# A selective scan spread over whole blocks, with its neighbours' preparation and ending beside it

## The chip, the cores and the metric

The kernel runs on one core of one Trainium2 chip. The metric is the device time of one execution in microseconds (us); the median of several runs counts. A NeuronCore has TensorE (PE, matrix products into PSUM, eight banks of 512 fp32 columns by 128 partitions), VectorE (DVE), ScalarE (ACT, activation functions from loadable tables), GpSimd (POOL) and the queue of SyncE (SP), which issues the DMAs here. Each engine works through its own program in order and waits on semaphores.

## The reference

Eight images of 192 channels by 48 x 48 pixels pass four layers, all in fp32:

```
L0: xz = x W_in;  u = silu(depthwise_conv3x3(xin) + b)          # 384 channels
    dt, B, C = split(u W_xp);  delta = softplus(dt W_dt + b_dt)
    h_t = exp(delta_t A) h_{t-1} + delta_t u_t B_t   (16 states) # over 2304 pixels
    y = h C + D u;  y = layer_norm(y) g + b;  y = y * silu(z)
    x = x + instance_norm(fuse(y W_out))
L1: x = causal_conv3x3(x, weights made from the mean of x)
L2: x = x + ifft2(mlp(fft2(layer_norm(x))));  x = x + mlp(layer_norm(x))
L3: x = x + proj(gelu(window_product(layer_norm(x))));  x = x + mlp(layer_norm(x))
```

## The kernel before

**Pieces.** Layer 0 of an image is cut into six pieces of 384 pixels (8 rows). A piece has three stages. `prepare` (line 427): input product, convolution (two of the three groups of 128 channels on VectorE with 18 instructions, the third on TensorE; all three on VectorE in pieces 1 and 4), SiLU, the small products, softplus, `delta*u`; B and C go to DRAM (`d["bc"]`). `scan` (571): 24 steps of two states for one channel group; a step is a product with B (L614), two recurrences (L631) and a product with C (L619) on VectorE, exponentials on ScalarE in groups of four, for two steps each (L604), a copy of the state on GpSimd (L644) and the sum over states on TensorE (L652) in the piece's three PSUM banks. B and C come back over all partitions by DMA (L587), two states at a time. `finish` (659): `y`, its layer norm, the gate, the output product, the store.

**Blocks.** Image 0's layer 0 comes first and alone (`setup_and_layer_0`), already with three stages of neighbouring pieces side by side. Then a loop of seven turns does layers 1 to 3 of image b beside layer 0 of image b+1, in six blocks (`later_layers`, 1532): piece j lies beside a part of the later layers:

- block 0: instance norm and causal convolution, the turn to token-major form, rows (layer norm and row transform), 2 of 13 frequency chunks
- block 1: 8 chunks (12 steps each: TensorE, GELU on ScalarE, TensorE; VectorE copies a finished chunk)
- block 2: 3 chunks, inverse rows, a layer norm, 2 of 6 units of the channel MLP
- block 3: 4 MLP units, a layer norm with a store, the window transform (VectorE), the products
- block 4: 752 small products of the corrections
- block 5: projection, layer norm, 6 MLP units

The last image's layers 1 to 3 end the program, without a piece beside them.

**What sets the order.** Every stage is a set of generators, one for each engine, which yield a due place between 0 and 1 before each step. `together` opens a block and merges all generators of an engine by due place into one program; `in_sequence(shares, ...)` puts stages one behind the other, with shares as their parts of the block (the first share is a lead, the last a tail), and between two stages lets **every** engine drain, count up one semaphore and wait until all have:

```
yield starts[n + 1]
eng.drain().then_inc(through, 1)
eng.wait_ge(through, len(names) * (n + 1))
```

So such a change of stage is a barrier for all that runs in the block (a wait with the line L166 in the profile; L175 is the end of a block). `SHARES` (1524) gives for each block the shares of the later layers and of the piece: in block 2 the piece is prepared in the first 15.9% of the due places, scanned to 63.8% and finished to 89.7%, while the later stages change at 58.4, 72.0, 80.8 and 89.3%. In the blocks with pieces the later layers use PSUM banks 0 to 4 in turn, the piece banks 5 to 7.

Of the kernel before, what the change touches and what calls it, by code (L numbers as in the profile page):

```python
# [128 lines left out]
class Core:  # L129
# [41 lines left out]

    def together(self, *stages):
# [26 lines left out]
    def even(self):  # L199

        if self.parity:
# [7 lines left out]
             w2=[48, 4, C], b2=[96, 2, 4], fc1b=[128, 1], fc2v=[128, 2], fc2b=[1, 1],  # L209
             m1=[96, 2, FF], m1b=[128, NF], m2=[128, NF, C], rows=[96, 5, C], lnv=[96, 6, 2], signs=[96, 16, 16], f1=[96, 2, FF], f1b=[128, NF],  # L210
# [131 lines left out]
def setup_sedenion(k):  # L342
# [6 lines left out]
    prod = ar[0:96, 17920:18176].rearrange("p (k j) -> p k j", k=16)  # L349

    def sync(sp):
        yield 0
        sp.dma_start(ws, d["wsed"]).then_inc(loaded, 16)
        yield .4
        sp.wait_ge(w_ready, 1)
        sp.dma_start(d["w_minus"], ws2).then_inc(stored, 16)
        yield .95
        sp.wait_ge(w_ready, 2)
        sp.dma_start(d["w_hat"], ws).then_inc(stored, 16)
        yield 1  # L360
        sp.wait_ge(stored, 32)

    def vector(dve):
# [5 lines left out]
        for mo in range(2):  # L369
# [3 lines left out]
            link(nc.vector.tensor_tensor(prod, k.t["signs"][:], v, ALU.mult))  # L373
# [23 lines left out]
    def tensor(pe):  # L397
        for mo in range(2):
            for j in range(16):
                yield .25  # L400
                if mo == 0 and j == 0:
                    pe.wait_ge(loaded, 16)
# [11 lines left out]
class PieceMemory:  # L414

    def __init__(self, loads_ahead, conv_shared, **parts):  # L420
        self.loads_ahead, self.conv_shared = loads_ahead, conv_shared
        self.x, self.u, self.delta, self.du, self.bc, self.banks = (parts[n] for n in ("x", "u", "delta", "du", "bc", "banks"))
        self.y, self.rstd, self.sz, self.tot, self.fo = (parts[n] for n in ("y", "rstd", "sz", "tot", "fo"))
        self.next = None


def prepare(k, b, j, mem):
# [3 lines left out]
    (loaded, kept_rows, border, in_mm, copied, conv, conv_pe, u_done, xp_mm, xp_done, dt_mm, soft, bc_out,  # L431
     delta) = k.sems(14)
    n_dve = ND - 1 if mem.conv_shared else ND
# [5 lines left out]
    bank = mem.banks  # L439
    dt_bank = [bank[(m + 1) % 3] for m in range(ND)]  # L440
# [25 lines left out]
    def tensor(pe):  # L466
        yield .02
        if mem.loads_ahead == 0 or j == 0:
            pe.wait_ge(loaded, 16)
        for m in range(ND):  # L470
            for kc in range(2):
                last = nc.tensor.matmul(bank[m][:, 0:n_tok], k.t["w_in"][:, kc, m * 128:m * 128 + 128],
                                        mem.x[:, kc, off:off + n_tok], start=kc == 0, stop=kc == 1)
            last.then_inc(in_mm, 1)

        for tap in range(9 if mem.conv_shared else 0):
            yield .12 + .3 * tap / 9
            if tap == 0:
                pe.wait_ge(copied, ND)
                if j in (0, NT - 1):  # L480
                    pe.wait_ge(border, 4 if j == 0 else 1)
            dy, dx = divmod(tap, 3)
            last = nc.tensor.matmul(bank[ND - 1][:, 0:TT].rearrange("p (r c) -> p r c", c=W), k.conv_diag[:, tap, :],
# [3 lines left out]
        yield .6  # L487
        for m in range(ND):
            pe.wait_ge(copied, m + 1)
            pe.wait_ge(u_done, min(ND, m + 1 + ND - n_dve))  # L490
            last = nc.tensor.matmul(bank[0][0:R + 2 * NS, 0:TT], k.t["w_xp"][:, m, :], mem.u[:, m, :],
                                    start=m == 0, stop=m == ND - 1)
        last.then_inc(xp_mm, 1)
        yield .65
        pe.wait_ge(xp_done, 1)
        for m in range(ND):
# [1238 lines left out]
```

## Time and profile before

| | us |
|---|---|
| median of 3 runs (lowest, highest) | 10675.05 (10657.68, 10682.98) |
| the profiled execution, its span | 10669.16, 10667.4 |
| busy PE, DVE, ACT, POOL | 7890.3, 7154.9, 4620.8, 909.2 |
| mean granted TensorE clock | 0.858 |
| image 0's layer 0 and set-up | 0 to 875 |
| seven turns of the loop | 1286.9 to 1292.8 each |
| last image's layers 1 to 3 | 763.1 |

Busy times are a share of the span in which an engine has an instruction in hand; no engine is busy throughout. A row of the stretches below has the bounds (us from the span's start), the length, busy time and number of instructions of PE, of its weight loads (PEld), of DVE, ACT and POOL, and then the granted TensorE clock as a part of full speed, the busy share of the DMA engines and the GB/s they moved. A fp32 matrix product is two TensorE instructions in the profile.

### The profile page before, as it was taken

Reading aid. Unit: us, or ns where it says so; the run is one execution under the profiler, and the core shown is the slowest. Engines: PE = TensorE matmul, PEld = TensorE weight load, DVE = VectorE, ACT = ScalarE, POOL = GpSimd, SP = SyncE. Lnnn points to the kernel's source line nnn. Section 1 sums busy time; section 2 is a strip of 40 time slices with the busy share of each in tenths; the row PEclk is TensorE's granted clock in tenths of the full one; section 3 lists DMA queues with packets and bytes.
Section 4 is the critical chain, followed back from the end, with each engine's and each line's share of the span. In section 5 each row is a group of like instructions: output and inputs, shape, how many; then the busy total and the mean of one; then the engine's idle time right before and its main releaser. Section 6 shows DMA issues by size and latency. Waiting matters only on the chain. (4 is left out here: it accounts for less than half of the span.)

```text
span 10667.4 us, 85212 instructions
## 1 busy us (share of the span) xinstructions
PE 7890.3 (74%) x29504; PEld 4989.2 (47%) x29504; DVE 7154.9 (67%) x10607; ACT 4620.8 (43%) x7285; POOL 909.2 (9%) x1262
## 2 busy tenths in 40 slices
PE   4665876858778587776778687786877868778678
PEld 2222445634456344553446444464445634456457
DVE  6997567766686776767666676667667775577232
ACT  2443643446424473245633455334643446434321
POOL 1110000100000010000100010000100100001000
PEclk6877988979889898888988889888998989879889
DMA  2112112121121111121111121112111121121110
GB/s 81 58 58 63 33 41 61 45 58 44 38 60 47 48 57 34 52 53 53 51 42 44 53 59 40 52 42 59 44 41 51 53 65 33 41 58 47 32 31 21
DMA packets 194902, 517.82 MB, mean 49 GB/s; under 512 B 15966, under 2 KB 74986, under 8 KB 188666
## 3 DMA queue, kind: packets, MB, share of 16 engines
q1 hardware_dynamic: 194458, 512.17, 17.6%
q8 instruction: 246, 4.03, 0.2%
q14 instruction: 198, 1.62, 0.1%
HBM read 434.25 MB, written 77.86 MB: 48 GB/s over the span
## 5 line engine op out<-in xcount | busy, mean ns | idle before, releaser
L652 PE MATMUL psum<-scan_work,ident 128*128 128x384 f32 x4608 | 2008.7, 564 | 1215.9 <-DVE scan_work L619 1213.9
L631 DVE TENSOR_TENSOR_SCAN scan_work<-decay,state,scan_work 128x384 f32<-128x384 f32 x2304 | 2211.3, 1001 | 1.8
L652 PEld LDWEIGHTS psum<-scan_work,ident 128*128 128x128 f32 x4608 | 894.9, 210 | 2108.0 <-DVE scan_work L619 1506.4
L604 ACT ACTIVATE decay<-delta,A 128x384 f32<-128x384 f32 x2160 | 1141.2, 603 | 710.5 <-DVE scan_work L631 637.6
L644 POOL COPY state<-scan_work 128x2 f32<-128x2 f32 x1152 | 879.2, 763 | 6551.7 <-DVE scan_work L631 6551.7
L614 DVE TENSOR_TENSOR scan_work<-delta_u,b_and_c 128x768 f32<-128x768 f32 x1080 | 1009.8, 935 | 430.7 <-DMA b_and_c<-bc_scratch 419.6
L619 DVE TENSOR_TENSOR scan_work<-scan_work,b_and_c 128x768 f32<-128x768 f32 x1152 | 1100.7, 955 | 82.1 <-POOL state L644 10.8
L1200 PE MATMUL psum<-arena,fc_idft 128*96 128x368 f32 (+1 forms) x2400 | 977.4, 491 | 129.2 <-ACT arena L1210 128.6
L1210 ACT ACTIVATE arena<-psum,fc1b 128x368 f32<-128x368 f32 (+1 forms) x1200 | 654.7, 566 | 792.6 <-PE psum L1186 766.7
L1186 PE MATMUL psum<-arena,dft_fc 96*128 96x368 f32 (+1 forms) x2400 | 969.4, 489 | 20.6 <-SPq L166 8.8
L1436 PE MATMUL psum<-arena 96*96 96x144 f32 x6016 | 819.5, 295 | 125.0 <-PEq L175 124.4
L1436 PEld LDWEIGHTS psum<-arena 96*96 96x96 f32 x6016 | 796.5, 170 | 205.3 <-issue 177.6
L1186 PEld LDWEIGHTS psum<-arena,dft_fc 96*128 96x128 f32 x2400 | 468.2, 197 | 375.9 <-issue 41.6
L1200 PEld LDWEIGHTS psum<-arena,fc_idft 128*96 128x96 f32 x2400 | 392.2, 167 | 503.8 <-ACT arena L1210 201.7
L1076 DVE TENSOR_TENSOR arena<-psum,arena 96x192 f32<-96x192 f32 x384 | 133.3, 347 | 616.2 <-PE psum L1050 616.1
L1037 PE MATMUL psum<-arena,m 96*128 96x384 f32 x1152 | 446.4, 543 | 47.4 <-DVEq L166 34.2
L548 DVE SCALAR_TENSOR_TENSOR u<-conv_in,conv_w,u 128x384 f32<-128x384 f32 x832 | 453.4, 606 | 0.1
L1037 PE MATMUL psum<-arena,f 96*128 96x384 f32 x1152 | 424.2, 514 | 32.7 <-DVEq L166 27.8
L604 ACT ACT_TABLE_LOAD x317 | 406.7, 1283 | 28.9 <-PEq L175 19.9
L1050 PE MATMUL psum<-m,arena 128*96 128x192 f32 x2304 | 402.7, 331 | 11.9 <-DVEq L166 11.9
L1050 PEld LDWEIGHTS psum<-m,arena 128*96 128x96 f32 x2304 | 380.9, 166 | 50.0 <-issue 21.2
L1050 PE MATMUL psum<-f,arena 128*96 128x192 f32 x2304 | 395.1, 326 | 8.7 <-DVE arena L1076 8.7
(200 smaller groups left out, 9222.5 us busy)
## 6 DMA issues: line engine op xcount, KB each, us to landing
b_and_c<-bc_scratch SPq DMA_DIRECT2D x384, 768.0 KB, 5.3
arena<-w_hat_scratch SPq DMA_DIRECT2D x8, 2304.0 KB, 12.9
arena<-w_minus_scratch SPq DMA_DIRECT2D x40, 432.0 KB, 4.1
arena<-fused_scratch SPq DMA_DIRECT2D x8, 1728.0 KB
arena<-in_x SPq DMA_DIRECT2D x8, 1728.0 KB
spec_in_scratch<-arena SPq DMA_DIRECT2D x48, 288.0 KB, 3.7
arena<-spec_out_scratch SPq DMA_DIRECT2D x16, 864.0 KB, 10.0
residual_scratch<-arena SPq DMA_DIRECT2D x8, 1728.0 KB, 7.8
```

The source lines that it names most:

```text
L604: nc.scalar.activation(k.a[:, n % (2 * ND), sub, :], mem.delta[:, m, :], ACT.Exp, scale=k.A[:, at:at + 1]).then_inc(decay, 1)
L614: nc.vector.tensor_tensor(k.hw[:, n % 3, :, :], mem.du[:, m, :].unsqueeze(1).to_broadcast([128, 2, TT]), k.bc[:, p % 2, 0, :, :], ALU.mult ...
L619: nc.vector.tensor_tensor(k.hw[:, n % 3, :, :], k.hw[:, n % 3, :, :], k.bc[:, (n // ND) % 2, 1, :, :], ALU.mult).then_inc(times_c, 1)
L631: nc.vector.tensor_tensor_scan(k.hw[:, n % 3, sub, :], k.a[:, n % (2 * ND), sub, :], k.hw[:, n % 3, sub, :], k.state[:, at:at + 1], ALU.mu ...
L644: nc.gpsimd.tensor_copy(k.state[:, m * NS + 2 * p:m * NS + 2 * p + 2], k.hw[:, n % 3, :, TT - 1]).then_inc(kept, 1)
L652: last = nc.tensor.matmul(mem.banks[m][:, 0:TT], k.t["ident"][:], k.hw[:, n % 3, sub, :], start=p == 0 and sub == 0, stop=p == NS // 2 - 1 ...
L1037: last = nc.tensor.matmul(k.P[:, n % 3, 0:Q], t[w1][:, kc, m * 128:m * 128 + 128], src[:, kc, 4 * (begin + j):4 * (begin + j) + 4, :].rear ...
L1050: last = nc.tensor.matmul(k.P[0:96, 3 + n % 2, 0:C], k.hid[:, j % 2, m, w * 96:w * 96 + 96], t[w2][:, m, :], start=m == 0, stop=m == NF - 1)
L1186: nc.tensor.matmul(k.P[:, n % 3, 0:cols], k.G[:, s, g * 128:g * 128 + 128], k.Rb[:, c0:c0 + cols], start=True, stop=True).then_inc(hid_mm, 1)
L1200: nc.tensor.matmul(k.P[0:96, 3 + j % 2, 0:cols], k.V[:, s, g, :], k.fh[:, n % NB, 0:cols], start=(s == 0 and g == 0), stop=(s == ns - 1 an ...
L1210: nc.scalar.activation(k.fh[:, n % NB, 0:cols], k.P[:, n % 3, 0:cols], ACT.Gelu, bias=k.t["fc1b"][:, 0:1]).then_inc(gel, 1)
L1436: last = nc.tensor.matmul(k.P[0:96, n % 5, q * NW:q * NW + NW], k.wsed[:, kc, i ^ kk, mo * 96:mo * 96 + 96], k.cw[:, kc, i, :], start=m == ...
```

## The change

Pieces overlap in the loop as well. In the middle blocks 1 to 4, `scan(j)` has the whole block; beside it `prepare(j+1)` has the first half and `finish(j-1)` 45% after it, with one barrier between them. Block 0 prepares piece 0 in the first 15% and then scans it with `prepare(1)` beside it; block 5 scans piece 5 with `finish(4)` beside it up to 80%, then `finish(5)` follows. The shares of the later layers are as before. For this:

- u, delta and `delta*u` have two sets, x three; the next piece's x is loaded at the start of a block (`fetch`)
- a scan that is `begun` finds its first B and C and the exponentials of its first two steps done: the scan before made them at its end. The ring of exponentials shrinks from 6 steps to 4 (`DEEP`)
- `prepare` and `finish` share one PSUM bank in the loop (bank 4; image 0 has three), `bank_free` makes TensorE wait for what empties it; the later layers have banks 0 to 3 (MLP: two for the hidden layer where there were three; chunks: one accumulator where there were two)
- the convolution's third group is on TensorE in all pieces; `dt + b` for the softplus moves from VectorE to a ReLU on ScalarE; the sums over channel groups for mean and variance move from VectorE adds to TensorE; `y` is made at the end of the scan
- `w2` (layer 1) is loaded for each image, the signs table in its set-up; the DMA scratch is set to 1024

The diff, cut to its core:

```diff
+    def beside(self, *stages):
+        def program(name):
+            return lambda eng: merged([st[name](eng) for st in stages if name in st])
...
+def fetch(k, b, piece, loaded):
+    def sync(sp):
+        yield 0
+        load_piece(k, sp, b, piece.j, piece, loaded)
...
+def prepare(k, piece, work, loaded):
+    emptied = [(copied, m + 1) for m in range(ND)] + [(u_done, 1), (xp_done, 1)] + [(soft, 2 * m + 2) for m in range(ND)]
+    def bank_free(pe, use):
+        if use >= len(work):
+            pe.wait_ge(*emptied[use - len(work)])
     def sync(sp):
-        if mem.loads_ahead == 0 or j == 0:
-            yield 0
-            load_piece(k, sp, b, j, mem, loaded)
         yield .6
         sp.wait_ge(xp_done, 1)
-        sp.dma_start(mem.bc, k.xp[R:R + 2 * NS, :]).then_inc(bc_out, 16)
+        sp.dma_start(piece.bc, k.xp[R:R + 2 * NS, :]).then_inc(bc_out, 16)
...
+            nc.scalar.activation(piece.delta[:, m, :], dt, ACT.Abs, bias=v[:, DT_B, m:m + 1]).then_inc(soft, 1)
+            nc.scalar.activation(piece.du[:, m, :], dt, ACT.Relu, bias=v[:, DT_B, m:m + 1]).then_inc(soft, 1)
...
-            nc.vector.tensor_scalar(mem.du[:, m, :], dt_bank[m][:, 0:TT], v[:, DT_B, m:m + 1], None, ALU.add).then_inc(delta, 1)
...
+def scan(k, piece, before=None, following=None, begun=False):
+    DEEP = 2 * DG
+    given = AHEAD if begun else 0
     def sync(sp):
+        for p in range(1 if begun else 0, NS // 2):
...
+        if following is not None:
+            yield .985
+            sp.wait_ge(following.bc_out, 16)
+            sp.wait_ge(times_c, N - ND)
+            bc_load(sp, following, 0, bc_next)
     def scalar(act):
+        for g in range(given, N, DG):
             yield max(0, g - DG) / END
-            if g >= 2 * ND:
-                act.wait_ge(scanned, 2 * (g + DG - 2 * ND))
+            if g >= DEEP:
+                act.wait_ge(scanned, 2 * (g + DG - DEEP))
...
+        for m in range(ND):
+            yield (N + .6 + .3 * m) / END          # y, after the last step
...
+def finish(k, piece, work):
+    MEAN, VAR, Z, OUT = 0, 1, 2, 2 + ND
+    emptied = [(cent, ND), (root, 1)] + [(z_done, m + 1) for m in range(ND)] + [(out, 1), (out, 2)]
+        for m in range(ND):
+            last = nc.tensor.matmul(bank(MEAN)[:, 0:TT], k.ones[:], y[:, m, :], start=m == 0, stop=m == ND - 1)
-        nc.vector.tensor_tensor(tot, y3[:, 0, :], y3[:, 1, :], ALU.add).then_inc(ysum, 1)
-        nc.vector.tensor_tensor(tot, tot, y3[:, 2, :], ALU.add).then_inc(ysum, 1)
...
@@ instance_norm_and_conv, sync
         sp.dma_start(fused, k.d["fused"]).then_inc(loaded, 16)
+        sp.dma_start(k.w2, k.d["w2"]).then_inc(w2_in, 16)
         sp.dma_start(k.xres, k.d["x"][b].rearrange("(a p) n -> p a n", p=96)).then_inc(loaded, 16)
@@ frequencies (and in like manner banks n % 4 for n % 5, MLP n % 2 for n % 3)
-            if j >= 2 and s == 0 and g == 0:
-                pe.wait_ge(got, j - 1)
-            nc.tensor.matmul(k.P[0:96, 3 + j % 2, 0:cols], k.V[:, s, g, :], k.fh[:, n % NB, 0:cols],
+            if j >= 1 and s == 0 and g == 0:
+                pe.wait_ge(got, j)
+            nc.tensor.matmul(k.P[0:96, 3, 0:cols], k.V[:, s, g, :], k.fh[:, n % NB, 0:cols],
...
-SHARES = (((9.6, 23.3, 4.0, 17.5, 45.6, 0.0), (6.9, 29.1, 45.4, 15.2, 3.4)),
-          ((3.6, 96.4, 0.0), (1.1, 24.3, 47.2, 26.5, 0.9)),
...
+SHARES = (((9.6, 23.3, 4.0, 17.5, 45.6, 0.0), (15, 82, 3)),
+          ((3.6, 96.4, 0.0), ()),
...
+          ((0.0, 24.0, 10.4, 65.6, 0.0), (80, 19, 1)))
+def piece_streams(k, nxt, j, shares, work):
+    if j == 0:
+        return [fetch(k, nxt, piece, first), load,
+                k.in_sequence((0,) + shares[:2] + (shares[2],), start,
+                              k.beside(scan(k, piece, None, k.pieces[1]), k.in_sequence((0, 95, 5), then)))]
+    if j + 1 < NT:
+        return [load, scan(k, piece, k.pieces[j - 1], k.pieces[j + 1], begun=True), k.in_sequence((0, 50, 45, 5), coming, ended)]
+    return [k.in_sequence((0,) + shares[:2] + (shares[2],), k.beside(main, ended), finish(k, piece, work))]
...
-            side_by_side.append(k.in_sequence(
-                piece, *(prepare(k, nxt, j, k.beside[j]), scan(k, nxt, j, k.beside[j]), finish(k, j, k.beside[j]))))
+            side_by_side += piece_streams(k, nxt, j, piece, [k.P[:, 4, :]])
```

## Rows read from the trace of the kernel before

**Rows 1.** Stretches of the fourth turn, block 0: to the first barrier, the rest.

```profile
4747.50:4817.80 70.30, 22.67 (x62) 11.81 (x62) 41.59 (x52) 25.14 (x24) 0.92 (x7) 0.62 0.24 57
4817.80:4977.10 159.30, 100.16 (x292) 51.33 (x292) 130.08 (x199) 78.53 (x127) 17.16 (x24) 0.85 0.25 67
```

**Rows 2.** Stretches of the same turn: block 1, then block 4.

```profile
4977.10:5176.90 199.80, 177.60 (x532) 95.05 (x532) 121.45 (x153) 134.75 (x203) 19.05 (x25) 0.97 0.13 41
...
5644.10:5820.20 176.10, 153.89 (x900) 125.14 (x900) 122.90 (x157) 47.11 (x78) 19.52 (x25) 0.94 0.14 40
```

**Rows 3.** Stretches: blocks 2, 3, 5, each in two parts; last, the turn's sum.

```profile
5176.90:5303.30 126.40, 90.71 (x254) 45.09 (x254) 101.89 (x121) 84.08 (x117) 19.50 (x24) 0.95 0.19 56
5303.30:5397.30 94.00, 64.67 (x248) 43.61 (x249) 46.56 (x133) 23.23 (x40) 0.21 (x2) 0.82 0.12 25
5397.30:5547.50 150.20, 119.66 (x410) 75.66 (x410) 100.53 (x154) 65.61 (x99) 14.01 (x22) 0.88 0.15 45
5547.50:5644.10 96.60, 51.31 (x223) 35.99 (x221) 75.98 (x92) 20.93 (x51) 0.75 (x4) 0.68 0.27 71
...
5820.20:5876.50 56.30, 44.48 (x186) 31.19 (x186) 41.88 (x124) 28.92 (x62) 0.66 (x2) 0.79 0.14 33
5876.50:6034.40 157.90, 140.78 (x556) 98.15 (x556) 106.08 (x138) 79.29 (x118) 19.97 (x25) 0.95 0.19 53
sum 1286.90, PE 965.92 PEld 613.02 DVE 888.93 ACT 587.59 POOL 111.76; mean PE 96.59 PEld 61.30 DVE 88.89 ACT 58.76 POOL 11.18
```

**Rows 4.** Stretches: block 2's scan, an image-0 block, the last image's corrections.

```profile
5211.40:5307.20 95.80, 63.68 (x176) 31.20 (x176) 88.96 (x99) 61.43 (x85) 19.25 (x24) 0.95 0.22 69
441.50:563.90 122.40, 79.26 (x166) 36.14 (x166) 110.93 (x137) 51.74 (x82) 21.01 (x26) 0.76 0.20 57
10430.60:10526.00 95.40, 95.33 (x752) 95.13 (x752) 6.34 (x11) 0.00 (x0) 0.00 (x0) 0.97 0.00 1
```

**Rows 5.** The chain that ended last: start, us, what, number of instructions.

```profile
10594.05 7.74 PE psum L1037 x24
10601.79 7.80 PE psum L1050 x48
```

**Rows 6.** Groups of instructions: busy us, mean ns, idle before, releaser.

```profile
L548 DVE SCALAR_TENSOR_TENSOR u<-conv_in,conv_w,u 128x384 f32<-128x384 f32 x832 | 453.4, 606 | 0.1
...
L689 DVE RECIPROCAL decay<-decay 128x384 f32<-128x384 f32 x42 | 107.0, 2548 | 75.9 <-ACT decay L738 75.9
...
L552 DVE TENSOR_SCALAR delta_u<-psum,vec 128x384 f32<-128x384 f32 x135 | 80.9, 614 | 275.2 <-ACT delta L526 274.4
...
L675 DVE TENSOR_TENSOR decay<-decay 128x384 f32<-128x384 f32 x42 | 23.4, 558 | 1.5
```

**Rows 7.** Waits of the whole span: us in total, times, longest.

```profile
DVE scan_work L614 <- DMA b_and_c<-bc_scratch: 447.7, 48, 18.7
...
ACT b_and_c L747 <- PE psum L723: 222.4, 77, 10.2
```

**Rows 8.** Timeline of block 0: start, us, what, [idle before, releaser].

```profile
4748.43 1.36 SPq L771 DMA_DIRECT2D arena<-fused_scratch  x1
...
4751.55 7.33 PE L472 MATMUL psum<-x_piece,w_in 96*128 96x432 f32 x12 [7.82 <-DMA x_piece<-in_x]
...
4768.16 0.87 DVE L545 TENSOR_SCALAR u<-conv_in,conv_w,vec 128x384 f32<-128x384 f32 x2 [24.03 <-DMA arena<-in_x]
...
4801.76 0.48 ACT L521 ACTIVATE x_proj<-psum 44x384 f32<-44x384 f32 x1 [1.44 <-PE psum L491]
...
4809.52 8.21 DVE L825 SCALAR_TENSOR_TENSOR arena<-arena,tap_weights 96x1152 f32<-96x1152 f32 x4
```

**Rows 9.** Timeline of block 2: VectorE's first inverse-rows add.

```profile
5320.44 0.55 DVE L1289 TENSOR_TENSOR arena<-psum,arena 96x384 f32<-96x384 f32 x1 [10.34 <-PE psum L1281]
```

**Rows 10.** Table loads of the exponentials: the whole loop, then block 1 alone.

```profile
L604 ACT ACT_TABLE_LOAD x294 | 377.2, 1283 | 8.7
...
L604 ACT ACT_TABLE_LOAD x11 | 14.1, 1283 | 0.3
```

More of the change, by code:

```diff
@@ L487, in tensor @@
         yield .6
-        for m in range(ND):
[L489 to L496, printed above, removed]
-            nc.tensor.matmul(dt_bank[m][:, 0:TT], k.t["w_dt"][:, m * 128:m * 128 + 128], k.xp[0:R, :],
+        for n, m in enumerate((ND - 1, *range(n_dve))):
+            pe.wait_ge(u_done, n + 1)
+            if n == 0:
+                bank_free(pe, XP)
+            last = nc.tensor.matmul(bank(XP)[0:R + 2 * NS, 0:TT], k.t["w_xp"][:, m, :], piece.u[:, m, :],
+                                    start=n == 0, stop=n == ND - 1)
+        last.then_inc(xp_mm, 1)
+        for m in range(ND):
+            yield .66 + .04 * m
+            if m == 0:
+                pe.wait_ge(xp_done, 1)
+            bank_free(pe, DT + m)
+            nc.tensor.matmul(bank(DT + m)[:, 0:TT], k.t["w_dt"][:, m * 128:m * 128 + 128], k.xp[0:R, :],
                              start=True, stop=True).then_inc(dt_mm, 1)
@@ L637, in vector @@
             outputs(n)
+        for m in range(ND):
+            yield (N + .6 + .3 * m) / END
+            dve.wait_ge(summed, N - ND + m + 1)
+            if m == 0 and before is not None:
+                dve.wait_ge(before.out_mm, 2)
+            nc.vector.scalar_tensor_tensor(k.y[:, m, :], piece.u[:, m, :], v[:, D_PAR, m:m + 1], piece.acc[m][:, 0:TT],
+                                           ALU.mult, ALU.add).then_inc(y_done, 1)
     def gpsimd(pool):
@@ L688, in vector @@
-        dve.wait_ge(root, 1)
-        nc.vector.reciprocal(mem.rstd, mem.rstd).then_inc(rstd, 1)
-        for m in range(ND):
-            yield .65 + .02 * m
+            yield .1 + .03 * m
+            dve.wait_ge(mean_mm, 1)
+            nc.vector.tensor_tensor(y[:, m, :], y[:, m, :], bank(MEAN)[:, 0:TT], ALU.subtract).then_inc(cent, 1)
+        yield .45
+        dve.wait_ge(root, 1)
+        nc.vector.reciprocal(rs, rs).then_inc(rstd, 1)
+        for m in range(ND):
+            yield .58 + .02 * m
@@ L727, in scalar @@
+            nc.vector.tensor_tensor(y[:, m, :], y[:, m, :], sz[:, m, :], ALU.mult).then_inc(gate, 1)
     def scalar(act):
         for m in range(ND):
-            yield .06 + .02 * m
+            yield .15 + .03 * m
+            act.wait_ge(cent, m + 1)
+            nc.scalar.activation(sz[:, m, :], y[:, m, :], ACT.Square).then_inc(sq, 1)
+        yield .38
+        act.wait_ge(var_mm, 1)
+        nc.scalar.activation(rs, bank(VAR)[:, 0:TT], ACT.Sqrt, bias=k.eps[:]).then_inc(root, 1)
+        for m in range(ND):
+            yield .45 + .05 * m
@@ L1521 @@
 CUTS = (0, 5, 13, 20, 27, 43)
-SHARES = (((9.6, 23.3, 4.0, 17.5, 45.6, 0.0), (6.9, 29.1, 45.4, 15.2, 3.4)),
[5 rows of a table removed]
+SHARES = (((9.6, 23.3, 4.0, 17.5, 45.6, 0.0), (15, 82, 3)),
+          ((3.6, 96.4, 0.0), ()),
+          ((1.9, 56.5, 13.6, 8.8, 8.5, 10.7), ()),
+          ((1.0, 52.2, 5.2, 8.3, 26.0, 7.3), ()),
+          ((2.3, 97.7, 0.0), ()),
+          ((0.0, 24.0, 10.4, 65.6, 0.0), (80, 19, 1)))
+def piece_streams(k, nxt, j, shares, work):
+    piece = k.pieces[j]
+    if j + 1 < NT:
+        loaded, = k.sems(1)
+        load = fetch(k, nxt, k.pieces[j + 1], loaded)
+    if j == 0:
+        first, = k.sems(1)
+        start, then = prepare(k, piece, work, first), prepare(k, k.pieces[1], work, loaded)
+        return [fetch(k, nxt, piece, first), load,
+                k.in_sequence((0,) + shares[:2] + (shares[2],), start,
+                              k.beside(scan(k, piece, None, k.pieces[1]), k.in_sequence((0, 95, 5), then)))]
+    ended = finish(k, k.pieces[j - 1], work)
+    if j + 1 < NT:
+        coming = prepare(k, k.pieces[j + 1], work, loaded)
+        return [load, scan(k, piece, k.pieces[j - 1], k.pieces[j + 1], begun=True), k.in_sequence((0, 50, 45, 5), coming, ended)]
+    main = scan(k, piece, k.pieces[j - 1], None, begun=True)
+    return [k.in_sequence((0,) + shares[:2] + (shares[2],), k.beside(main, ended), finish(k, piece, work))]
 def later_layers(k, b, nxt):
```

399 lines of the change are left out of this document (196 added, 203 removed), and 4 rows, old and new, of the table SHARES.

## The prediction

> **What bounds the kernel now.** The sums by stretch come first: the chain that ended last covers only the last image and serves for prices. A turn of the loop takes 1286.9 us with TensorE busy 966 and VectorE 889 [rows 3], so neither is the bound throughout; the reader is to see who is short in which stretch. In block 1 TensorE is busy 177.6 of 199.8, in block 4 153.9 of 176.1, and its clock is near full (0.97, 0.94) [rows 2]: TensorE sets these. In blocks 0, 2 and 3 both have 58 to 107 us to spare (block 3: 171 and 177 busy of 246.8) [rows 1, 3]. The spare time has a pattern. While a piece is scanned, VectorE is nearly full: 88.96 of 95.8 us [rows 4]. While it is prepared or finished, short chains run through four engines and VectorE waits. The second view is the timeline of block 0, whose start is such a chain: the normalisation waits 20 us for its loads and ends at 70 us [rows 8]. The third is image 0, which already runs three pieces' stages together: 110.9 busy of 122.4 [rows 4]. So overlap does fill VectorE when nothing else is there; whether it does beside the later layers is the question.
>
> **Prices.** A scan step costs VectorE 88.96/24 = 3.7 us. A TensorE instruction of 384 columns costs 7.74/24 = 0.3225, one of 192 columns 7.80/48 = 0.1625 [rows 5]. So a step costs TensorE 4 x 0.3225 = 1.29, an MLP unit (24 wide, 48 narrow) 15.5. A prepared piece has 42 instructions (13.5 us), 24 where all convolution is on VectorE; a finish has 28 now and 36 after (11.6 us).
>
> **Work removed and added.** VectorE loses per piece three adds of the bias (L552, 0.614) and four sums over groups (0.558 like L675), 4.1 us, and in pieces 1 and 4 nine convolution steps of 0.606, 5.5 us [rows 6]: 35 us a turn. TensorE gains 8 instructions per finish and 18 in each of pieces 1 and 4: 84 x 0.3225 = 27 us a turn. ScalarE gains three ReLUs, hidden as it is the least busy of the three (588 of 1287); uncovered they cost 3 x 0.6 a piece (L552 the nearest row), 11 us a turn. `w2` (0.15 MB beside 3.5 MB of loads) is hidden in the same wait, or costs 1 us a turn. Two hidden banks of the MLP still cover a pass of 0.6 with a product of 4 x 0.3225 = 1.29. Of the smaller DMA scratch no row shows anything; I take nothing, as B and C are fetched three steps ahead. The wait for B and C at a scan's start, 447.7/48 = 9.3 us a piece [rows 7], goes in all pieces but each image's first. These are small beside the move itself, which I cost block by block: a barrier forces what is due before it to be done by all engines, so I take each stretch between barriers, see who has most work in it, and add what such stretches lose today.
>
> **Block 1 (199.8).** 532 instructions become 532 + 18 + 8 = 558, at most 180 us at the full clock (the chunks are a little narrower). Today 532 x 0.3225 = 172 takes 199.8, 28 lost, mainly while the scan keeps VectorE full. VectorE falls to some 110 of 200 spread evenly, so less is lost; but x is now loaded at the block's start (product 4 us after the block opens in [rows 8]), one PSUM bank serves 15 products in turn, and one accumulator is left for the chunks. I take 20: **200, no change**.
>
> **Block 4 (176.1).** 752 corrections take 95.4 us alone [rows 4]; the other 148 instructions become 174, 56 us: 151.5. Today 143 takes 176, 33 lost, because 24 x 3.7 = 89 us of scan must fit in half the due places. That is gone; I take 17 for the starts and the bank: **169, -7**.
>
> **Block 2 (220.4).** By the barrier at 58.4% (126.4 us today) 0.584 x 26 = 15.2 scan steps are due instead of 24. VectorE falls from 102 to 69, TensorE from 254 to about 225 instructions, 73 us, 76 at its clock. With 12 lost: 88, -38. The other 8.8 steps, 33 us less 4 us of removed passes, fall among the inverse rows, the norm and the MLP, serial stages; some 5 hide in the wait for the transform's DMA (VectorE idle 10.3) [rows 9]: 94 becomes 118. **-14**.
>
> **Block 3 (246.8).** By 53.2% (150.2 us) 13.8 steps are due instead of 20. TensorE has 62 (four MLP units) + 18 + 13.5 = 93, 96 at its clock, 13 lost: 109. The 6.3 steps moved, 23 us, land where VectorE is the bound (76 of 96.6), less 4: 116. **-21**.
>
> **Block 5 (214.2).** To the barrier at 34.4% (56.3 us) preparation leaves (some 14 us of VectorE) and 11.2 steps come (41) with a part of finish (4): +31, of which 6 hide in the first wait for the residual: 81. After it TensorE has 93 (MLP) + 16.5 + 7 + 11.6 = 128 where it had 135 and took 157.9; with 19 lost, 147. **+14**.
>
> **Block 0 (229.6).** Here a queue is passed. The piece's wait on SP for `xp_done` is due at 0.6 x 15 = 9.0%, the normalisation's loads at 9.6%; before, the wait was due at 6.9 + 0.6 x 29.1 = 24.4% and the loads went out 0.9 us into the block [rows 8]. Now they stay queued behind SP until the projection is there: x at 4 us, three products taking turns with their copies in one bank (10), convolution 18 x 0.606 (11), SiLU, product and copy: about 27. The loads then need the 19.7 us they need now (4748.43 to 4768.16), so VectorE starts the statistics at about 47 us instead of 20.6. From there the chain took 49.6 us to its last pass (L825) with VectorE busy 41.6 [rows 1, 8]; 10.9 of convolution is done before, but 5.7 scan steps, 21 us, come in, and a barrier: 65. So 112 for 70.3. The rest had 130 us of VectorE in 159.3; 5.7 steps (21) and the finish (some 10) leave, most of `prepare(1)` (12) comes: 111, at 0.87 (0.82 now, with the finishing chain in it), and a tail: 130. **+12**.
>
> **Sum.** 0 - 7 - 14 - 21 + 14 + 12 = -16 a turn, -112 in seven turns. Image 0: five blocks lose 4.1 us of passes and some 4 of the start wait each: -40. The last image: twelve times a product waits for a copy of about 0.56 (L675 is its nearest row), less the product that is ahead: 0 to 7, I take 5. Against the profiled 10669 (1.8 us over its span and within the runs, whose median is 10675): **10522, say 10525**. The unknown is what a stretch loses; 3 us more or less in each of a turn's 25 stretches is 525 us in seven turns, more than the effect.
>
> **Against the skill.** The exponentials' group in block 1 loads its table 11 times for 12 groups, and in the loop 294 times for 42 x 12 = 504, 1.283 us each, with 8.7 us of idle time ahead of all of them [rows 10]. The Trainium skill (ScalarE: Activation LUTs, Table sets: the hidden batching unit) says to batch activations by table set, which a scan spread among GELUs does less than before. Its section What ACT_TABLE_LOAD costs puts 1.38 us of drain beside the 1.283; the trace agrees with the load and shows no such drain, and with it 420 more switches would be an estimated 1118 us of ScalarE.
>
> **Rivals.**
>
> *The one bank (slower).* `prepare` has to wait for its bank 7 times a piece and `finish` 6 times, with TensorE's whole queue behind it. ScalarE may be in a group of exponentials; the row for a product waited for in turn is 222.4/77 = 2.9 us [rows 7], the low end 0. I allowed about 0.7. In blocks 1, 4 and 5, where TensorE sets the pace, about 40 waits of 1.7 cost 40 us a turn more: 10805; at 2.9, 88 more: 11140. From about 1.2 us a wait it eats the whole gain. For it: these products stand a few per cent of a block ahead of their copies. Against: as many waits in series cost little in the prepare stages of today, where TensorE is busy over 90%. Chance 0.24, at 10830.
>
> *Barriers cost less (faster).* The longest work of the stretches above is 174 (VectorE in block 0: 52 + 11 + 111), 180, 76 + 76, 96 + 95, 152 and 73 + 128: 1050. If overlap works as in image 0 (0.906) everywhere, that gives 1159, -128 a turn: 9740. Halfway, 10130. Against: three barriers remain in each of blocks 2 and 3 and the chains behind them. Chance 0.16.
>
> *Table switches.* 504 - 294 = 210 more groups, two loads each, is 539 us; all on the path 11060 (the skill's rule above is this one). Against: block 1 pays 11 of 12 already, and ScalarE is busy 588 of 1287. Chance 0.06.
>
> *It gives back what it takes.* VectorE idles at other places than now, and blocks 2 and 3 gain only what 0 and 5 lose: 10650 to 10690. Chance 0.12, over half of it within the bound.
>
> **Numbers.** The likeliest has 0.42, its own range 10420 to 10640. About 0.2% (21 us) is what runs here can tell from no change. Faster: 0.40 + 0.16 + 0.02 = 0.58; within: 0.07; slower: 0.24 + 0.06 + 0.05 = 0.35. The range takes in half of the fast rival and the one-bank rival to 2 us a wait: 10200 to 10950.
>
> **What will show it.** In block 0 the statistics (L785 now) begin 40 to 50 us after the block opens, and the loads' issue stands behind the store of B and C. Blocks 2 and 3 are shorter, by their first parts; 0 and 5 longer; 1 within 10 us. TensorE's waits on copies of `prepare` and `finish` in block 1 sum to under 10 us. If blocks 1 and 4 grow by 15 or more each with such waits, the bank is the cause; if they grow with GELU waits behind exponentials, the tables. I am wrong if block 0's loads leave early, or if a stretch loses twice what I gave it.

## The result, and the profile after

The changed kernel takes 10799.26 us (median of 3 runs, 10798.28 to 10808.85) against 10675.05: 1.0122 times as long, interval 1.0099 to 1.0145. It is slower by 1.2%, where 1.4% faster was forecast. The profiled execution took 10798.28 us, 129 more than that of before. By parts: image 0 went from 875.0 to 823.8 (-51), the last image's layers from 763.1 to 764.7 (+2), and a turn of the loop from 1289.9 to 1315.5 in the mean of seven (+25.6, in all +179). So overlap gained where pieces stand alone, and lost in the loop.

The fourth turn by stretches (columns as in [rows 1]): block 0 in two parts, block 1, blocks 2 and 3 in two parts each, block 4, block 5 in two parts. Block 3 is cut at 5569.7, where its barrier lets the engines go on, as in [rows 3]; the expectations further down cut it 8 us earlier (109 and 136).

```profile
4774.80:4885.80 111.00, 49.71 (x100) 23.02 (x100) 64.37 (x77) 37.16 (x47) 9.70 (x13) 0.61 0.25 62
4885.80:5022.20 136.40, 96.10 (x268) 49.30 (x268) 108.14 (x178) 74.81 (x116) 15.06 (x19) 0.82 0.25 62
5022.20:5235.70 213.50, 188.99 (x558) 101.86 (x558) 111.80 (x137) 139.73 (x208) 18.89 (x25) 0.94 0.14 39
5235.70:5336.70 101.00, 84.74 (x228) 43.65 (x228) 72.53 (x89) 69.68 (x100) 13.52 (x17) 0.89 0.18 51
5336.70:5452.80 116.10, 77.15 (x282) 49.27 (x282) 71.65 (x157) 36.24 (x59) 2.63 (x8) 0.81 0.15 36
5452.80:5569.70 116.90, 105.95 (x388) 70.31 (x388) 75.89 (x125) 58.65 (x84) 8.74 (x15) 0.93 0.12 38
5569.70:5697.40 127.70, 65.82 (x250) 42.16 (x250) 97.12 (x114) 35.28 (x74) 25.97 (x10) 0.68 0.26 72
5697.40:5855.20 157.80, 152.20 (x926) 124.60 (x926) 113.44 (x141) 51.04 (x83) 20.12 (x26) 0.97 0.14 45
5855.20:5933.20 78.00, 51.32 (x200) 35.14 (x200) 70.71 (x150) 46.79 (x85) 5.34 (x11) 0.85 0.24 64
5933.20:6085.60 152.40, 136.23 (x544) 94.98 (x544) 68.25 (x96) 63.76 (x93) 11.38 (x13) 0.97 0.10 32
sum 1310.80, PE 1008.20 PEld 634.29 DVE 853.89 ACT 613.15 POOL 131.35; mean PE 100.82 PEld 63.43 DVE 85.39 ACT 61.31 POOL 13.13
```

Beside [rows 1 to 3] the reader sees the move that was forecast: VectorE has 35 us less work in the turn (853.89 for 888.93), the first parts of blocks 2 and 3 are 25 and 33 us shorter, block 4 is 18 shorter, blocks 0 and 5 longer. But block 3's second part took 127.7 for 96.6, and block 1 213.5 for 199.8. There TensorE has 11.4 us more in hand (188.99 for 177.60, with 26 more instructions), and its idle time, which was to fall, is 24.5 us where it was 22.2.

Where TensorE stood idle is seen at an edge, the change from one block to the next. The timeline of SP, of TensorE and of ScalarE at the change from block 1 to block 2 (5235.8):

```profile
5221.57 0.61 SPq L804 DMA_DIRECT2D fused_scratch<-gates  x1
5224.53 0.92 SPq L1304 DMA_DIRECT2D spec_out_scratch<-arena  x2
5225.55 3.16 SPq L613 DMA_DIRECT2D b_and_c<-bc_scratch  x1
5236.16 0.33 SPq L587 DMA_DIRECT2D x_piece<-in_x  x1
```

```profile
5228.88 2.02 PE L1253 MATMUL psum<-arena,fc_idft 128*96 128x368 f32 x6
5239.75 2.93 PE L491 MATMUL psum<-x_piece,w_in 96*128 96x384 f32 x4 [8.85 <-DMA x_piece<-in_x]
```

```profile
5230.96 2.13 ACT L619 ACTIVATE decay<-delta,A 128x384 f32<-128x384 f32 x4
```

SP's own waits in these 15 us (the first began before them):

```profile
SPq L804 <- ACT gates L798: 55.5, 1, 55.5
SPq L634 <- DMA b_and_c<-bc_scratch: 6.6, 1, 6.6
SPq L1304 <- DMA fused_scratch<-gates: 2.3, 1, 2.3
```

SP stands 55.5 us until the chain of `finish` has made the piece, stores it (L804), waits for that store, stores layer 2's finished sums (L1304), and only then fetches the next piece's first B and C (L613). It waits 6.6 us until they have landed (L634), and the block closes at 5235.8; ScalarE, the last of the others, was done at 5233.1. Then x is fetched, and the next block's first product waits for it until 5239.75. TensorE's idle is 8.85 us, at one edge of five in a turn. At the four edges of this turn that have a store, it leaves SP 8.1 to 14.2 us before the close, and the fetch behind it lands in the last 2.1 us. The waits of the whole span (total us, times, longest) show the same and two other waits:

```profile
PE psum L491 <- DMA x_piece<-in_x: 215.7, 29, 13.9
PE psum L743 <- ACT gates L787: 144.0, 49, 9.5
DVE scan_work L658 <- DMA b_and_c<-bc_scratch: 52.1, 15, 6.6
DVE scan_y L688 <- PE psum L752: 48.3, 14, 6.0
```

VectorE's 447.7 us for B and C [rows 7] are down to 52.1, as forecast; what replaced them stands at the edges. L743 is a z product that waits for the copy of the one before it in the one bank; L688 is `y`, which stands behind the output product of `finish` (L752).

### The profile page after: what moved, and what is told of

Read it like the earlier page. It is cut to its first block and busy times, and to the rows that moved or that the text cites. A ratio compares the mean times of both kernels' runs of the same rounds, so it can differ in the third digit from the quotient of the medians.

```text
span 10796.4 us, 86099 instructions
## 1 busy us (share of the span) xinstructions
PE 8191.1 (76%) x30140; PEld 5150.0 (48%) x30140; DVE 6886.6 (64%) x10145; ACT 4802.7 (44%) x7508; POOL 1042.9 (10%) x1262
## 5 line engine op out<-in xcount | busy, mean ns | idle before, releaser
L704 PEld LDWEIGHTS psum<-scan_work,ident 128*128 128x128 f32 x4608 | 945.9, 217 | 1787.7 <-DVE scan_work L663 1208.2
L696 POOL COPY state<-scan_work 128x2 f32<-128x2 f32 x1152 | 1012.6, 879 | 7711.9 <-DVE scan_work L676 7474.7
L619 ACT ACTIVATE decay<-delta,A 128x384 f32<-128x384 f32 x2304 | 1226.0, 603 | 693.9 <-DVE scan_work L676 469.7
L658 DVE TENSOR_TENSOR scan_work<-delta_u,b_and_c 128x768 f32<-128x768 f32 x1152 | 1091.8, 948 | 392.1 <-PE psum L704 204.5
L1239 PE MATMUL psum<-arena,dft_fc 96*128 96x368 f32 (+1 forms) x2400 | 1001.0, 503 | 16.7 <-SPq L166 8.4
L1489 PEld LDWEIGHTS psum<-arena 96*96 96x96 f32 x6016 | 769.5, 165 | 126.5 <-issue 80.3
L1270 DVE COPY arena<-psum 96x368 f32<-96x368 f32 (+1 forms) x104 | 56.0, 538 | 907.2 <-PE psum L1253 907.2
L491 PE MATMUL psum<-x_piece,w_in 96*128 96x384 f32 (+2 forms) x576 | 320.8, 698 | 395.6 <-DMA x_piece<-in_x 215.7
L503 PE MATMUL psum<-conv_in,conv_diagonals 128*128 128x384 f32 x864 | 382.0, 544 | 66.8 <-DVEq L166 59.8
## 6 DMA issues: line engine op xcount, KB each, us to landing
arena<-fused_scratch SPq DMA_DIRECT2D x8, 1728.0 KB, 10.8
arena<-in_x SPq DMA_DIRECT2D x8, 1728.0 KB, 17.8
```

What stands on the lines that cost most here:

```text
L619: nc.scalar.activation(k.a[:, n % DEEP, sub, :], of.delta[:, m, :], ACT.Exp, scale=k.A[:, at:at + 1]).then_inc(sem, 1)
L658: nc.vector.tensor_tensor(k.hw[:, n % 3, :, :], piece.du[:, m, :].unsqueeze(1).to_broadcast([128, 2, TT]), k.bc[:, p % 2, 0, :, :], ALU.mu ...
L696: nc.gpsimd.tensor_copy(k.state[:, m * NS + 2 * p:m * NS + 2 * p + 2], k.hw[:, n % 3, :, TT - 1]).then_inc(kept, 1)
L704: last = nc.tensor.matmul(piece.acc[m][:, 0:TT], k.t["ident"][:], k.hw[:, n % 3, sub, :], start=p == 0 and sub == 0, stop=p == NS // 2 - 1 ...
L1239: nc.tensor.matmul(k.P[:, n % 3, 0:cols], k.G[:, s, g * 128:g * 128 + 128], k.Rb[:, c0:c0 + cols], start=True, stop=True).then_inc(hid_mm, 1)
L1489: last = nc.tensor.matmul(k.P[0:96, n % 4, q * NW:q * NW + NW], k.wsed[:, kc, i ^ kk, mo * 96:mo * 96 + 96], k.cw[:, kc, i, :], start=m == ...
```

## The experiments

The table has each kernel's ratio to the kernel before, and its blocks in the loop: from a block's first instruction to the next block's, mean over seven turns.

| kernel | ratio (interval) | image 0, us | blocks 0, 1, 2, 3, 4, 5, us | turn, us |
|---|---|---|---|---|
| changed | 1.0122 (1.0099-1.0145) | 823.8 | 247.6 213.8 219.2 244.6 158.8 231.6 | 1315.5 |
| loads first | 1.0049 (1.0034-1.0065) | 826.7 | 235.0 214.4 219.2 244.4 158.8 231.2 | 1303.1 |
| prefetch early | 1.0055 (1.0038-1.0072) | 823.2 | 245.6 208.5 214.1 245.3 158.7 232.6 | 1304.7 |
| x ahead | 1.0042 (1.0028-1.0056) | 825.5 | 247.3 207.5 214.9 244.7 154.9 232.0 | 1301.3 |
| scan early | 1.0075 (1.0053-1.0097) | 825.1 | 247.3 213.9 216.3 238.4 158.6 232.2 | 1306.6 |
| three edits | 0.9894 (0.9878-0.9911) | 823.9 | 233.2 205.0 211.3 242.2 154.7 232.4 | 1278.9 |
| and scan early | 0.9797 (0.9781-0.9814) | 820.8 | 233.2 205.0 208.2 233.2 155.5 232.6 | 1267.7 |
| **order turned** | 0.9827 (0.9811-0.9843) | 825.1 | 248.2 200.9 205.7 230.6 153.3 232.5 | 1271.1 |
| block 3 alone | 1.0153 (1.0136-1.0170) | 825.1 | 247.6 214.0 218.5 246.5 158.5 231.8 | 1316.9 |
| turned, loads | 0.9748 (0.9732-0.9765) | 825.8 | 234.2 200.8 207.5 230.1 153.0 231.9 | 1257.4 |
| turned, loads, scan | 0.9681 (0.9664-0.9697) | 819.2 | 234.0 200.3 198.9 226.4 154.8 233.1 | 1247.5 |
| end at 80% | 0.9817 (0.9801-0.9833) | 823.1 | 233.8 207.1 204.9 234.4 158.2 231.1 | 1269.6 |
| image 0, one bank | 1.0148 (1.0131-1.0165) | 835.0 | 248.0 214.3 219.2 244.8 158.7 232.6 | 1317.6 |
| image 0 turned | 1.0164 (1.0147-1.0181) | 864.6 | 248.7 214.1 218.4 244.8 158.7 232.7 | 1317.4 |
| z together | 1.0150 (1.0133-1.0166) | 830.8 | 247.8 212.5 221.3 247.2 161.0 232.8 | 1322.7 |

**Loads first.** In `prepare` of piece 0 in the loop:

```diff
-        yield .6
+        yield .66            # 9.9% of block 0; norm_conv's loads: 9.6%
         sp.wait_ge(xp_done, 1)
```

> The wait on SP for xp_done in block 0 moves from 9.0% to 9.9% of the due places, behind the normalisation's loads (9.6%); nothing else changes. Theory 'queue': the loads leave about 1 us into the block instead of 27.5, the statistics start some 25 us earlier, and the first part of block 0 falls from 111 to 86-92 us (the convolution's VectorE work now mixes with the statistics). 20 us a turn, 140 in seven: about 10660. Rival 'work': the stretch is as long as its VectorE work and chains make it (64 us busy, three barriers' worth of chains), so the first part stays above 105 and the total within 35 us of the changed kernel's 10799.

The loads left 2.7 us into the block and the total fell by 0.7%, but block 0 by only 12.6 us. VectorE's waits in its first part, in the changed kernel:

```profile
DVE bn_parts L837 <- DMA arena<-in_x: 25.5, 1, 25.5
```

and with the loads first:

```profile
DVE delta L575 <- ACT delta L555: 11.2, 1, 11.2
...
DVE bn_parts L837 <- DMA arena<-in_x: 1.6, 1, 1.6
```

With 23.9 us of the wait for the loads gone, the wait for ScalarE's softplus that lay beneath it shows: 11.2. So the queue is real, at half its length, between the two theories.

**Prefetch early.** In `scan`: B, C and the next piece's exponentials due at 0.88 for 0.985 and 0.99.

```diff
-            yield .985
+            yield .88
             sp.wait_ge(following.bc_out, 16)
...
-            yield .99
+            yield .885
             act.wait_ge(following.delta_done, 1)
```

> The next piece's first B and C and its first exponentials are due at 88% of the scan's places instead of 98.5 and 99%. Theory 'edges': at each block's end SP first waits for the store of the finished piece and then alone fetches B and C (about 6 us), and ScalarE loads a table and makes exponentials last, with TensorE idle for some 9 us where it was 2.8 before; with both done earlier each of blocks 0 to 4 ends 3 to 6 us sooner: 15 to 30 us a turn, 105 to 210 in all, 10590-10695. Rival 'moved': the ending chain of finish (output product, copy, store) sets the end anyway, and the wait goes there: less than 5 us a turn, 10765-10800.

Blocks 1 and 2 became 5 us shorter each, block 0 two, 3 and 4 not at all: 10.8 a turn, less than "edges" asked, more than "moved".

**x ahead.**

```diff
+def fetch_ahead(k, b, piece, ended, done):       # in block j for piece j + 2
...
+        yield .74 if ended is not None else 0
+        if ended is not None:
+            sp.wait_ge(ended.z_mm, ND)
+        load_piece(k, sp, b, piece.j, piece, done)
+        yield 1
+        sp.wait_ge(done, 16)
...
```

> In the loop x of a piece is loaded one block before it is prepared (at 74% of the block before, behind the last z product; in block 0 two pieces at the start), so that prepare's first product waits for no load. Theory 'edges': TensorE's 7 us of waiting at the start of blocks 1 to 4 go, 28 times 5 to 7 us: 140 to 195 off, 10605-10660. Rival 'moved': the time goes into the next wait of the block's start (the first copies, the first chunk or the convolution), and less than 2 us a block is gained: 10745-10800.

Blocks 1, 2 and 4 fell by 6.3, 4.3 and 3.9, block 3 by nothing: 14.2 a turn, 0.8% of the time. It lies halfway between the theories. Block 3 had nothing to give: TensorE's 29 waits for x in the changed kernel are one in image 0 and one in each block 0, 1, 2 and 4 of the seven turns; block 3 opens with a product of the MLP.

**Scan early.** All due places of `scan`'s steps times 0.64 in block 2, 0.6 in block 3.

```diff
-            yield n / END
+            yield n / END * part          # and in like manner on each engine
```

> In blocks 2 and 3 the 24 scan steps are due in the first 64 and 60% of the block instead of all of it; y, the prefetch and finish stay where they are. Theory 'serial': a step due beside the window transform, the inverse rows or a norm adds its full 3.7 us there, beside the MLP and the chunks it is partly covered. Block 3's second part falls from 136 to some 105 and its first rises from 109 to 122; block 2's second part falls from 116 to 100 and its first rises from 101 to 110: 24 us a turn less, 170 in all, about 10630. Rival 'work': VectorE becomes the bound of the first parts (24 steps, 89 us, and 14 of the next piece's convolution) and they grow by what the second parts lose: within 5 us a turn, 10765-10835.

The steps did move: in the fourth turn block 3's first part took 137.0 and its second 100.9 (116.9 and 127.7 in the changed kernel, cut in the same way), block 2's 117.3 and 98.5 (101.0 and 116.1). The net over seven turns is 6.2 and 2.9 us a turn. About four fifths are given back, nearer to "work": where the steps go, TensorE and VectorE are now busy 98.8 and 100.9 of block 2's 117.3 us, 121.4 and 109.5 of block 3's 137.0.

**Three edits together, and with the early scan.**

> The three edits of the loads, the prefetch and x together (block 0's loads ahead of the wait for xp_done; B, C and exponentials of the next piece at 88%; x one block ahead). Theory 'edges and queue': they remove different waits, one in block 0, two at both sides of the boundaries of blocks 1 to 4, so their gains add: 12.4, 10.8 and 14.2 us a turn singly, 37 together, 262 of the loop; the turn falls from 1315 to 1278, under the 1290 of the kernel before, and the whole to about 10530, 0.988 of the kernel before. Rival 'one edge': the prefetch and x remove the same idle time of a boundary seen from two sides, so only the larger of the two counts: 27 us a turn, 10600, 0.994.

> The three edits above and the scan's steps early in blocks 2 and 3. Theory 'serial stages': the 9 us a turn that the early scan gave alone come on top, as it works in other places: some 60 us less than the run above, 10470. Rival: with the edges gone the early scan only fills what they left empty, and the two runs agree within 25 us.

36.6 us a turn for 37.4 singly: the gains add, and this kernel beats the one before. At the edge shown above TensorE now idles 0.9 us (that product is L504 in this kernel):

```profile
PE psum L504 <- PEq L183: 0.9, 1, 0.9
```

With the early scan it takes 10457.92 us; that is worth 11 a turn here, and the rival is refuted.

**Order turned.** `prepare` and `finish` change places in blocks 1 to 4, and nothing else:

```diff
-        return [..., k.in_sequence((0, 50, 45, 5), coming, ended)]
+        return [..., k.in_sequence((0, 45, 50, 5), ended, coming)]
```

> In blocks 1 to 4 the order is turned: finish(j-1) in the first 45%, prepare(j+1) in the 50% after it; nothing else changes. Theory 'edges': the store of the finished piece leaves SP long before the block's end, y waits for no late product, and x has landed when prepare begins, so the 5 us of the prefetch's delay and the 6 us of x go in blocks 1, 2 and 4; but the first exponentials now wait for a delta made just before: 10 to 15 us a turn less than the changed kernel, 10650-10690 where it has 10790. Rival 'serial': prepare's 11 us of convolution and its chain now lie in the serial second parts of blocks 2 and 3 and cost more there than finish did: no gain, 10780-10850.

This one edit takes 2.9% off the changed kernel, far more than either theory gave, and changes the sign: 10485.71 us, faster than before. Blocks 1 to 4 fall by 12.9, 13.5, 14.0 and 5.5 us; 0 and 5 stay. The same edge as above in this kernel (block 2 opens at 5084.8):

```profile
5062.40 0.90 SPq L1304 DMA_DIRECT2D spec_out_scratch<-arena  x2
5063.40 3.15 SPq L613 DMA_DIRECT2D b_and_c<-bc_scratch  x1
5085.20 0.33 SPq L587 DMA_DIRECT2D x_piece<-in_x  x1
```

```profile
5080.35 2.02 PE L1253 MATMUL psum<-arena,fc_idft 128*96 128x368 f32 x6
5084.87 3.21 PE L730 MATMUL psum<-scan_y,ones_over_di 128*128 128x384 f32 x6 [2.50 <-PEq L183]
```

No store of a piece stands before the prefetch, which goes out 21 us ahead of the edge instead of 10; the block opens with the sums of `finish` over `y` (L730), which is there, and x has half a block to land. TensorE idles 2.5 us for 8.85. In the whole span:

```profile
PE psum L491 <- DMA x_piece<-in_x: 73.6, 8, 14.1
PE psum L743 <- ACT gates L787: 30.8, 32, 2.5
```

**Block 3 alone.** `(0, 26, 26, 48)` for block 3, so that both parts lie beside the MLP.

> In block 3 alone prepare(4) has the first 26% and finish(2) the next 26%, so that both lie beside the MLP units and finish is gone from the norm, the transform and the products. Theory 'serial': finish's chain through one bank costs its length among these stages; block 3's second part falls from 136 to about 115, its first rises from 109 to 118: 12 us a turn less, 84 in all, about 10705. Rival 'scan': the ten scan steps there (37 us of VectorE) are what lengthens it; the second part falls by less than 8 and the first rises by 8: within 2 us a turn, 10780-10800.

No gain, as "scan" had it in total, but not by its reason. Block 3's two parts, cut where the barrier lets the engines go on, in this kernel, then with the order turned:

```profile
5454.70:5589.50 134.80, 118.66 (x418) 77.18 (x418) 82.38 (x136) 67.87 (x99) 7.67 (x15) 0.90 0.12 35
5589.50:5701.80 112.30, 52.85 (x220) 35.97 (x220) 90.25 (x104) 24.13 (x58) 12.43 (x11) 0.65 0.28 79
```

```profile
5290.50:5399.00 108.50, 102.34 (x390) 70.10 (x390) 70.51 (x118) 53.84 (x81) 8.24 (x15) 0.95 0.14 43
5399.00:5520.50 121.50, 64.76 (x249) 39.79 (x250) 101.50 (x123) 36.65 (x76) 26.41 (x10) 0.71 0.27 74
```

The first part takes 135 with both in it, 117 with `prepare` alone (changed) and 108.5 with `finish` alone. The second takes 112 with neither, 128 with `finish` and 121.5 with `prepare`. So among the norm, the transform and the products `finish` costs 15 us and `prepare` 9, and beside the MLP `finish` is the cheaper one by 8: both speak for the turned order, and putting both beside the MLP gains nothing.

**Turned, with loads first, and with the early scan.**

> finish first and then prepare in blocks 1 to 4, and block 0's loads ahead of the wait for xp_done. The two touch different blocks. Theory: the gains add, 44 us a turn (blocks 1 to 4) and 12 (block 0): turn 1259, in all about 10400, 0.975 of the kernel before. Rival: block 0 gives part of the 12 us on to block 1, which now begins with finish: above 10440.

> As the run above and the scan's steps due in the first 64 and 60% of blocks 2 and 3. Theory 'serial stages': 9 us a turn less again, and a little more since prepare's convolution now lies in the second parts: 10320-10345, 0.969. Rival: with prepare in the second part its wait chain sets it, not VectorE's work, and nothing is gained: within 25 us of the run above.

Both came out as the theories' sums: 10393.79 and 10322.81 us, a turn 13.7 and then 9.9 us shorter. The second is the fastest of all, 3.2% under the kernel before and 4.4% under the changed one.

**End at 80%.** The three edits with `(0, 42, 38, 20)`, order as in the change.

> The kernel with the three edits (loads, prefetch, x ahead), and prepare(j+1) and finish(j-1) in the first 42 and the next 38% of blocks 1 to 4, so that the order stays prepare, then finish, but finish's chain ends at 80% instead of 95%. Theory 'chain at the end': what the turned order gains beyond the prefetch and x (24 us a turn) is that the chain of finish is not the last thing of a block, with y, store and prefetch behind it; the place of its end counts, not the order: 15 to 24 us a turn under the three edits, 10385-10450. Rival 'order': finish costs more wherever it lies behind prepare (among the serial stages of blocks 2 and 3, with the z products' copies in turn), so ending it earlier moves little: 10520-10560.

9.3 us a turn under the three edits, between the two theories: blocks 2 and 3 gain 6.4 and 7.8, while 1 and 4 lose 2.1 and 3.5.

**The bank.** Image 0 with `range(1)` banks for `range(3)`; and, as z products waited 144 us for copies, a kernel with the due places of the three z products and copies drawn together, in image 0 as well as in the loop.

> Image 0's prepare and finish use one PSUM bank in turn, as in the loop, instead of three; the loop is that of the changed kernel. Theory 'bank small': a product waits for its copy some 12 times a piece at 0.6 us or less, partly beside VectorE's work: image 0's part grows by 5 to 35 us, the whole to 10795-10830. Rival 'one bank': 13 waits of 2 us or more a piece, each with TensorE's queue behind it, 25 us a piece and 150 in all: 10930 or more.

> Only the due places of finish's three z products and their copies are drawn together (0.40, 0.425, 0.45 and 0.425, 0.45, 0.475 instead of 0.40, 0.45, 0.50 and 0.45, 0.50, 0.55), so that in block 2 all three copies are due before the barrier at 72% and none stands on ScalarE behind the norm's square root. Theory 'bank behind a barrier': TensorE's 8.7 us of waiting for the second copy in block 2 go, and block 2 falls from 219 to 210-213: 45 to 60 us in all, 10730-10750. Rival: the wait is taken over by the barrier or the third product, block 2 falls by less than 3: 10775-10800.

Two banks fewer cost image 0 11 us. With the z products together their wait fell:

```profile
PE psum L743 <- ACT gates L787: 95.6, 56, 3.7
```

48 us less waiting, and the time did not fall (1.0150): block 2 took 221.3 for 219.2, a turn 7.2 us more. So cutting this wait does not shorten the blocks, and "bank behind a barrier" falls. Two more kernels say the same: the three edits together shortened the time by 2.3% with this wait at 146.5, and the fastest kernel has more of it (58.1) than the turned one with the loads first (31.8). With the order turned (30.8) and with the end at 80% (94.6) the wait and the time fell together, which does not tell one from the other.

**Image 0 turned**: `prepare` first, as in the loop.

> In image 0 alone, where nothing lies beside the pieces and three PSUM banks serve them, prepare(j+1) comes before finish(j-1), as the loop has it; the loop is that of the changed kernel. Theory 'edges': the order costs at the block's edges wherever it is (x waited for, the store ahead of the prefetch, y behind the output product), so the four blocks of image 0 that hold both lose 5 to 10 us each: image 0's part goes from 824 to 844-864 and the whole to 10810-10830. Rival 'later layers': the order costs only through the barriers and the bank beside the later layers: image 0's part stays within 8 us of 824.

Image 0's part grew by 41 us, 10 for each of the four blocks that hold both, where no later layer lies beside it. TensorE's wait for x in that part, in this kernel and then in the changed one:

```profile
PE psum L491 <- DMA x_piece<-in_x: 66.8, 5, 17.9
```

```profile
PE psum L491 <- DMA x_piece<-in_x: 13.9, 1, 13.9
```

The order costs about as much a block at both places of the kernel (in the loop 45.9 over four blocks, 11.5 each).

## Why the prediction was wrong

**The step that failed is the loss of the stretches in blocks 1 to 3**: "I take 20", "With 12 lost", "13 lost", "less 4: 116". They were scaled from what such stretches lost before, without a term for the order of `prepare` and `finish`. The text did see that x is loaded at the block's start, and put it into a round number. Block 1 lost 33.5 of 213.5 (180 forecast as work), for 20: 24.5 is idle time of TensorE, and 9 is work that the 180 left out, as the 532 instructions of before already took 177.6 [rows 2] and not 172. Block 2's first part took 101.0 for 88, block 3's parts 116.9 for 109 and 127.7 for 116; block 2's second part was right (116.1 for 118). Block 2's first part lost 25 over the 76 of work, twice what it was given, which the text had named as a sign of being wrong.

With the order turned, and all else of the change in place, blocks 1 to 3 take 200.9, 205.7 and 230.6 for 200, 206 and 226, block 1 with 14.5 us idle. So the order, put at nothing, is worth 44 us a turn or 311 in all, and without it the losses are near those allowed. That the turn then comes out at 1271 as forecast is luck in part: blocks 0, 3 and 5 are 6.6, 4.8 and 4.3 us above their forecasts, and block 4, 153.3 for 169, makes up for them. The forecast's example of overlap, image 0, has `finish` first in both kernels (line 1506 of the kernel before); with `prepare` first it loses 10 us a block there, too.

The other things that the change put at little (the shorter ring of exponentials, fewer banks for the later layers, the DMA scratch) had no run of their own. In the last image, where only the later layers run, the change cost 1.6 us; for the loop it is not shown what each costs.

**What the order costs.** Of the 46 us that blocks 1 to 4 gain by turning, the prefetch and x ahead (in the kernel with the three edits, of which the loads first belong to block 0) give back 23: 8.8 of 12.9 in block 1, 7.9 of 13.5 in block 2, 2.4 of 14.0 in block 3, 4.1 of 5.5 in block 4. So about half of the price stands at the edges; the other half is inside the blocks, since with the three edits TensorE idles less at the edge shown (0.9 us) than with the order turned (2.5). Ending `finish` earlier gives back 6.4 more in block 2, which is then on the level of the turned order, and 7.8 in block 3, but costs 5.6 in blocks 1 and 4. Some 4 us in each of blocks 1 and 3 stay open.

**The wait for B and C at a scan's start** was to go in all pieces but each image's first. VectorE's wait went, from 447.7 to 52.1. But the fetch now has to land before the block closes, behind the store, and the forecast had no term for that.

**Block 0.** The queue step was right in place and time: loads 27.5 us into the block (27 forecast), statistics 46.5 (47), first part 111 (112).

```profile
4802.28 0.41 SPq L822 DMA_DIRECT2D arena<-fused_scratch  x1
...
4821.25 5.61 DVE L837 BATCH_NORM_STATS2 bn_parts<-arena 96x6 f32<-96x384 f32 x12 [25.52 <-DMA arena<-in_x]
```

The delay is worth less than its length: taking it out gained 12.6, since a softplus lay beneath it. The second part took 136.4 for 130.

**Blocks 4 and 5, image 0.** Block 4 went to 157.8 for 169 forecast: it lost 6 us over the 151.5 of work, for 17, at a clock of 0.97. Block 5 took 230.4 (228). Image 0 gained 51 for 40. The last image lost 1.6, for 5.

**The rivals.** *One bank* had the sign, and 10830 lies near the time, but by luck: its 2.9 us a wait is met (144.0/49), yet in the run that moved this wait alone (z together) the time did not follow. In block 1, where it was to be read, the copies cost TensorE 4.0 us:

```profile
PE psum L743 <- ACT gates L787: 3.4, 1, 3.4
PE psum L491 <- ACT conv_in L531: 0.6, 1, 0.6
```

No run gives the loop a second bank, so what the bank itself costs there is not shown; in image 0 two banks fewer cost 11 us.

*Table switches*: block 1 loads the exponentials' table 11 times, as before. The whole span, before and then changed:

```profile
L604 ACT ACT_TABLE_LOAD x317 | 406.7, 1283 | 28.9 <-PEq L175 19.9
```

```profile
L619 ACT ACT_TABLE_LOAD x379 | 486.3, 1283 | 19.4 <-DVE scan_work L676 9.0 <-PEq L183 3.1
```

That is 62 x 1.283 = 80 us of ScalarE, for 539 in the rival. The Trainium skill says to batch activations by table set (ScalarE: Activation LUTs, Table sets: the hidden batching unit); the trace agrees that a scan spread among GELUs loads its table more often. But these loads don't decide: the turned kernel has 365 of them and is 2.9% faster than the changed one, the three edits together have 393 and are 2.3% faster.

*Gives back what it takes* has the direction for blocks 0 and 5 (in the fourth turn +17.8 and +16.2), but 2 and 3 gained only 3.3 and 2.2, and it had no place for block 1 (+13.7). *Barriers cost less* was not reached: the fastest kernel here takes 10323, not 10130.

## What to carry to other kernels

When stages of neighbouring pieces share a block that ends in a barrier for all, price the edge by itself: what is issued last on each queue, what must have landed before the block closes, and what the next block's first product needs. Put first what finds all it needs there, and put no store that ends a long chain ahead of the fetch for the next block; here that was finishing before preparing, worth 10 to 11 us a block, about half of it at the edges. A wait that is removed from a queue is worth only what it is longer than the wait beneath it, and a large sum of waits on one engine says nothing until a run moves it.

## What was not expected of the hardware

A fetch of B and C whose issue began 10.2 us before the edge (5225.55) was still what the block's closing waited for. In the median such a fetch takes 5.1 us from issue to landing:

```profile
b_and_c<-bc_scratch SPq DMA_DIRECT2D x384, 768.0 KB, 5.1
```

This one took 3.16 us to issue and 9.8 until it had landed. It is one of seven in the loop, one in each turn, all at this place: directly behind the two stores of layer 2's sums (L1304) that were still under way they take 3.15 to 3.16 us to issue and 9.6 to 10.0 to land. With the order turned, where they stand in the same place, it is 3.14 to 3.17 and 9.7 to 10.2; with the prefetch early, ahead of these stores, none of the 384 fetches takes more than 1 us to issue. So the long fetch goes with the place behind these stores; why the issue itself lasts longer there is not shown.
